# Row transposes of the second list inside units 46 to 48, pads from unit 38, fewer identity products, router weights forward, a woven end

## The diff under test

1. `FILL_FIRST` goes from 30 to 15 and `FILL_LAST` from 16 to 7.
2. In step 7 the router weights of batch 6 stand three to four slots earlier on DVE, and ACT does a `silu` on one column (`warm`) before `down_read` of the last slot, which brings the table load with it.
3. At the border, the row transposes of unit 48 stand in unit 46, those of 49 in 47, and those of 50 and 51 in 48; the same on ACT. PE's read of the list's experts (`load_pack`) stands after unit 46.
4. The pads' addresses are computed in step 8 and no longer with the last table, and the pads are loaded at units 38 to 41. SP's order becomes W42 p p W43 p p W44 p p W45 p p W46, rows 48 to 51, W47 W48, rows 52 to 55, W49 W50.
5. At the end, batch 5 goes to DVE and ACT as batches 0 to 4 do, and PE adds only batches 6 and 7. Batches 4 and 5 are applied by DVE's `c_out`, and ACT normalizes only batches 2 and 3. The results are loaded at units 58, 59, 60, 62 and 63, the first strands of DVE's adds stand in unit 60, the first squares in unit 61. The small operations of a root are woven with the adds or the outputs of another batch, and the order of the stores is 0, 1, 2, 4, 5, 6, 3.

```diff
+BORDER_ROWS = {N1 - 3: (), N1 - 2: (N1,), N1 - 1: (N1 + 1,), N1: (N1 + 2, N1 + 3)}
+BORDER_PACK = N1 - 2
...
-C_GROUPS = ((0, 1), (1, 2), (3, 2))
+C_GROUPS = ((0, 1), (1, 2), (3, 2), (5, 1))
...
-STORES = (0, 1, 2, 5, 3, 6, 4)
+STORES = (0, 1, 2, 4, 5, 6, 3)
...
-FILL_FIRST = 30
-FILL_LAST = 16
+FILL_FIRST = 15
+FILL_LAST = 7
...
-LAST_ROWS_AT = (3, 5)
-C_LOAD_AT = (58, 59, 61, 62, 64)
-C_STRANDS = {61: 3, 62: 3, 63: 2, 64: 3, 65: 3, 66: 3, 67: 3, 68: 2, 69: 4, 70: 1}
-SQUARES_AT = {63: 5, 64: 5, 65: 6, 66: 4, 67: 4, 68: 4, 69: 4}
+LAST_ROWS_AT = (2, 4)
+C_LOAD_AT = (58, 59, 60, 62, 63)
+C_STRANDS = {60: 3, 61: 3, 62: 3, 63: 3, 64: 3, 65: 3, 66: 2, 67: 4, 68: 3, 69: 3, 70: 2}
+SQUARES_AT = {61: 2, 62: 4, 63: 4, 64: 4, 65: 4, 66: 4, 67: 5, 68: 5, 69: 4, 70: 4}
 QUARTERS = 4
-SUMMED = B - 3
-PADS_AT = (40, 41, 42, 43)
+SUMMED = B - 2
+BY_UNITS = 5
+PADS_AT = (38, 39, 40, 41)
+L_PADS_AT = (82, 83, 84)
...
-E_WEIGHTS_AT = (84, 85, 86, 87, 88)
+E_WEIGHTS_AT = (81, 82, 83, 84, 85)
...
+        def rows_before(n):
+
+            return BORDER_ROWS.get(n, range(n + X_AHEAD, min(n + X_AHEAD + 1, UNITS)))
...
-                if n + X_AHEAD < (N1 if n < N1 else UNITS):
-                    transpose_x(n + X_AHEAD)
+                for row in rows_before(n):
+                    transpose_x(row)
...
+                if n == BORDER_PACK:
+                    load_pack(LISTS)
...
+                        if s == B - 1:
+                            A(warm[:, :], minus1[:, 0:1], ACT.Silu)
                         down_read(i - DOWN_AFTER)
...
+            def weave(a, z):
+
+                for _ in itertools.zip_longest(a, z):
+                    yield
...
             def last_stage():
 
                 yield from c_adds(0)
                 yield from c_adds(1)
...
+                yield from c_adds(2)
+                yield from weave(c_scale(0), itertools.chain(c_adds(3), c_adds(4)))
+                yield from routed_out(0)
                 yield from c_scale(1)
                 yield True
...
+                yield from routed_out(1)
+                yield from weave(c_scale(2), c_adds(5))
                 yield from c_add_out(2)
...
+                yield from weave(c_scale(3), routed_out(4))
+                dv.wait_ge(sq_done, 1)
+                yield from weave(own_root(B - 2, range(NT)), routed_out(5))
+                yield from summed_out(B - 2)
+                yield from c_add_out(3)
+                first, second = range(NT // 2), range(NT // 2, NT)
+                dv.wait_ge(sq_done, 2)
+                yield from own_root(B - 1, first)
+                dv.wait_ge(sq_done, 3)
+                yield from weave(own_root(B - 1, second), summed_out(B - 1, first))
+                yield from summed_out(B - 1, second)
```

More of the change, by code:

```diff
@@ L62 @@
 ALONE_UNIT = (B - MIX) * QU
-C_GROUPS = ((0, 1), (1, 2), (3, 2))
+C_GROUPS = ((0, 1), (1, 2), (3, 2), (5, 1))
 FUSED = 2
-C_OUT_AT = 3
-STORES = (0, 1, 2, 5, 3, 6, 4)
+STORES = (0, 1, 2, 4, 5, 6, 3)
 X1_TILES = {2: range(0, 2), 3: range(2, 5), 4: range(5, 6), 5: range(6, 8)}
@@ L433, in sum_banks @@
         def sum_banks(b):
-            return ((bank_g[1], bank_t[0]), (bank_g[0], bank_p[0]), (bank_h[0], bank_p[1], bank_t[1], bank_h[1]))[b - SUMMED]
+            return ((bank_g[0], bank_p[0]), (bank_h[0], bank_p[1], bank_t[1], bank_h[1]))[b - SUMMED]
         def summed(b, t):
@@ L604, in _ @@
             y_landed(SECOND_DONE)
-            for b in range(SUMMED, B - 1):
+            for b in range(BY_UNITS, B - 1):
                 load_pair(b)
@@ L1048, in _ @@
                 plain(LISTS - 1, n, e)
-            load_pack(LISTS)
-            for i in range(X_AHEAD):
-                transpose_x(N1 + i)
+                if n == BORDER_PACK:
+                    load_pack(LISTS)
             for n in range(N1, UNITS):
@@ L1319, in squares, with plain @@
                         ins.then_inc(sq_done, 1)
-            def plain(n, z):
-                if n + X_AHEAD < z:
-                    x_of(n + X_AHEAD)
+            def plain(n):
+                for row in rows_before(n):
+                    x_of(row)
                 silu_of(slot_of(n))
@@ L1336, in _ @@
             for n in range(PLAIN_UNIT, N1):
-                plain(n, N1)
-            for i in range(X_AHEAD):
-                x_of(N1 + i)
+                plain(n)
             for n in range(N1, UNITS):
-                plain(n, UNITS)
+                plain(n)
                 for _ in range(SQUARES_AT.get(n, 0)):
@@ L1346, in _ @@
             act.wait_ge(hid_sb, PLAIN + UNITS - PLAIN_UNIT)
+            for _ in range(BY_UNITS * NT - sum(SQUARES_AT.values())):
+                next(pieces)
+            c_norm(2)
             for _ in pieces:
                 pass
-            c_norm(2)
             squares(SUMMED)
@@ L1352, in _ @@
             squares(SUMMED + 1)
-            c_norm(4)
-            squares(SUMMED + 2)
         @block.vector
@@ L1792, in table, with pads @@
                 yield from numbers(j * QU, (j + 1) * QU)
+            def pads():
+                wait(cnt_at[0])
+                c = inc(v.tensor_tensor(pad_f[:, :], cnt[:, :], region[:, :], ALU.add))
+                yield
+                wait(c)
+                v.tensor_copy(pad_i[:, :], pad_f[:, :]).then_inc(pads_ready, 1)
+                yield
             def last_table():
                 wait(cnt_at[0])
-                inc(v.tensor_tensor(pad_f[:, :], cnt[:, :], region[:, :], ALU.add))
                 inc(v.tensor_scalar(tl_i[:, 0:NE], cnt4[:, :], float(W - 1), None, ALU.add))
@@ L1802, in last_table @@
                 wait(c)
-                v.tensor_copy(pad_i[:, :], pad_f[:, :]).then_inc(pads_ready, 1)
                 c = inc(v.tensor_scalar(tl_s[:, :], tl_i[:, :], 8, None, ALU.arith_shift_right))
@@ L1879, in mixed @@
                         (slots(s - 1, 1 - par), M_SLOTS_AT if early else L_SLOTS_AT),
-                        (weights(s - 1, 1 - par) if s >= B - 1 else nothing(), E_WEIGHTS_AT if early else L_WEIGHTS_AT)]
+                        (weights(s - 1, 1 - par) if s >= B - 1 else nothing(), E_WEIGHTS_AT if early else L_WEIGHTS_AT),
+                        (nothing() if early else pads(), L_PADS_AT)]
                 spine = main(s, par)
@@ L1982, in routed_sum, with own_root, routed_out, summed_out @@
                 return kept(b, (NT + t) * E, (NT + t + 1) * E)
+            def weave(a, z):
+                for _ in itertools.zip_longest(a, z):
+                    yield
+            def own_root(b, tiles):
+                t = slice(tiles.start, tiles.stop)
+                yield from root(r_t[:, b - SUMMED, t], sq[:, b, t], ve[:, t], nt_[:, t])
+            def routed_out(b):
+                g = [b >= first for first, _ in C_GROUPS].count(True) - 1
+                at = (b - C_GROUPS[g][0]) * NT
+                return c_out(b, r_c[:, g, at:at + NT], functools.partial(routed_sum, b))
+            def summed_out(b, tiles=range(NT)):
+                return c_out(b, r_t[:, b - SUMMED, :], functools.partial(summed, b), tiles)
             def last_stage():
```

23 lines of the change are left out of this document (removed).

## The program it belongs to

```python
x = x + layernorm(attention(layernorm(x)))        # linear attention, 16 heads of 8
x = x + layernorm(ffn(layernorm(x)))

# ffn, on rows xf:
xn = (xf - mu) * rsqrt(var + 1e-5) * ln_scale + ln_bias
probs = softmax(xn @ gate_w.T)                    # 8 experts
w = the two largest of a row, divided by their sum (one-hot weights)
out = swiglu(xf, sWg, sWu, sWd)                   # shared expert, INTER 256
for e in range(8):
    out = out + w[:, e] * swiglu(xf, Wg[e], Wu[e], Wd[e])
```

## Baseline

| | |
|---|---|
| median of 3 runs | 501.37 us (501.34 to 502.7) |
| profiled execution | 503.69 us |
| span of it | 501.6 us, mean granted PE clock 0.985 |
| PE busy | 446.8 us (89%) |
| DVE, ACT, POOL busy | 320.3, 304.9, 268.7 us |

### Its profile

The page is one execution under the profiler, slowest core; times in us unless marked ns, Lnnn a source line. Parts: engine busy times, 40 slices in busy tenths (PEclk is TensorE's granted clock), DMA queues, the critical chain, the costliest instruction groups (busy, mean ns, idle before and its releaser), DMA issues.

```text
span 501.6 us, 9824 instructions
## 1 busy us (share of the span) xinstructions
PE 446.8 (89%) x2614; PEld 360.3 (72%) x2614; DVE 320.3 (64%) x1471; ACT 304.9 (61%) x843; POOL 268.7 (54%) x325
## 2 busy tenths in 40 slices
PE   5879988789879998999899989999999799989991
PEld 3649666566667777777777777688689589978841
DVE  5596887978587358736863586468528213238876
ACT  5553877869744675477447844654655345538891
POOL 4000017356276317771777177757777777777730
PEclk9999999999999999999999999999999889999998
DMA  7882001141442423252325332543167677679748
GB/s 238 273 314 73 2 0 61 35 122 59 114 113 81 134 74 121 79 161 83 108 92 160 87 120 82 165 136 107 56 195 230 170 230 210 185 273 418 260 114 327
DMA packets 41848, 73.46 MB, mean 146 GB/s; under 512 B 8801, under 2 KB 23650, under 8 KB 40770
## 3 DMA queue, kind: packets, MB, share of 16 engines
q1 hardware_dynamic: 33154, 54.07, 35.3%
q0 software_dynamic: 8640, 18.76, 10.6%
HBM read 45.41 MB, written 27.39 MB: 145 GB/s over the span
## 4 chain that ended last, share of the span: by engine, by line
PE 55%; DVE 17%; ACT 10%; SPq 5%; issue 5%; DMA 4%; POOL 3%; DVEq 0%; POOLq 0%
PE bank_g L910 8%; PE bank_h L910 7%; PE bank_h L935 7%; PE bank_p L910 3%; PE bank_g L918 3%; PE bank_h L945 3%; PE bank_h L918 3%; POOL slots_dram L677 2%; PE bank_h L849 2%; DMA wgu_slots<-wgu_dram 2%; PE bank_p L725 2%; DVE keep L1513 2%; DVE st_r L1406 2%; PE bank_t L832 2%; PE bank_t L935 2%
## 5 line engine op out<-in xcount | busy, mean ns | idle before, releaser
L677 POOL DMA_INDIRECT slots_dram<-u_rows,slot_i x128 | 123.8, 967 | 157.1 <-DVE u_rows L1651 120.2
L687 POOL DMA_INDIRECT routed_dram<-pair_rows,yi x142 | 139.4, 982 | 49.7 <-issue 36.3
L1481 DVE TENSOR_TENSOR hid_s<-act_s,bank_h 128x512 f32<-128x512 f32 x68 | 46.5, 684 | 82.6 <-PE bank_h L910 53.6
L935 PEld LDWEIGHTS bank_h<-wdn,hid_s 128*128 128x128 f32 x408 | 53.3, 192 | 16.8 <-issue 15.3
L910 PE MATMUL bank_h<-xbT,wgu_slots 128*128 128x256 f32 x224 | 58.9, 386 | 2.8 <-DVE hid_s L1481 2.8
L910 PE MATMUL bank_g<-xbT,wgu_slots 128*128 128x256 f32 x224 | 59.2, 387 | 1.2 <-DMA wgu_slots<-wgu_dram 0.9
L1227 ACT ACTIVATE pair_rows<-bank_h,yw 128x128 f32<-128x128 f32 x102 | 31.9, 364 | 46.2 <-PE bank_h L935 46.0
L935 PE MATMUL bank_h<-wdn,hid_s 128*128 x408 | 54.3, 276 | 4.2 <-ACT pair_rows L1227 2.9
L1108 ACT ACTIVATE act_s<-bank_g 128x512 f32<-128x512 f32 x68 | 40.4, 594 | 22.6 <-PE bank_g L918 12.6
L910 PEld LDWEIGHTS bank_h<-xbT,wgu_slots 128*128 128x128 f32 x224 | 42.5, 192 | 10.8 <-DVE hid_s L1481 5.1
L910 PEld LDWEIGHTS bank_g<-xbT,wgu_slots 128*128 128x128 f32 x224 | 38.7, 193 | 5.8 <-DMA wgu_slots<-wgu_dram 1.5
(11 more groups left out here) (348 smaller groups left out, 980.9 us busy)
## 6 DMA issues: line engine op xcount, KB each, us to landing
wgu_slots<-wgu_dram SPq DMA_DIRECT2D x71, 256.0 KB
wgu_slots<-slots_dram SPq DMA_DIRECT2D x36, 144.0 KB, 2.5
xb<-slots_dram SPq DMA_DIRECT2D x35, 144.0 KB, 2.5
keep<-in_L_attn_x SPq DMA_DIRECT2D x8, 512.0 KB, 4.0
work<-routed_dram SPq DMA_DIRECT2D x4, 1024.0 KB, 6.6
out_dram<-keep SPq DMA_DIRECT2D x7, 512.0 KB, 6.7
routed_dram<-pair_rows,yi POOLq DMA_INDIRECT x142, 2.7
wgu_dram<-keep SPq DMA_DIRECT2D x2, 1024.0 KB, 5.5
```

Of the source, the lines that this page charges most:

```text
L677: g.indirect_dma_start(slots_dram, bass.IndirectOffsetOnAxis(ap=slot_i[k % 2][:, c * NT + t:c * NT + t + 1], axis=0), u_row[k % 2][:, t, : ...
L687: g.indirect_dma_start(routed_dram, bass.IndirectOffsetOnAxis(ap=yi[:, h % (2 * YB), at:at + 1], axis=0), yb[h % YB][:, at, :], None).then ...
L935: last = mm(y_bank(n)[:, t * E:(t + 1) * E], hid[:, k % RING, c * W + t * P:c * W + (t + 1) * P], wdn[:, ds(e, 1), c * E:(c + 1) * E].rear ...
L1481: v.tensor_tensor(hid[:, k % RING, :], act_g[k % (RING if k >= PLAIN else 2)], up_bank(k)[:, :], ALU.mult).then_inc(hid_sb, 1)
```

## Timing with the edit

Change in run time: -1.1%.

The changed kernel takes 496.54 us in the median of 4 runs (496.53 to 498.18), beside 502.03 us of the kernel before in the same series (501.34 to 502.74, 4 runs): ratio 0.9894, 95% interval 0.9861 to 0.9926. So it is faster by 1.1 to 1.2%, 5.3 to 6.2 us; forecast were 6.4, and a time of 495.0. The profiled execution took 496.54 us with a span of 494.8, 6.8 less than the one of before (503.69 us, 1.7 above its median).

The account below looks back on a forecast made before the run. No engine was taken as the bound everywhere (PE 55% of the chain). 2.9 (step 1), 1.75 (step 7 to last product) and 1.8 (end) were summed to 6.4, so 501.37 became 495.0 us; range 491.5 to 499.0.

Parts of the forecast that it names:

- rival C: Units 46, 47 and 61: new waits take what border and units 58 to 70 would gain; 498.0 us, chance 0.18.
- Fill of step 1: Step 1: with 15 fill calls PE's transposes start when DVE's u is ready, at 45.71; gain 2.9 us.
- rival E: Steps 1 and 8, units 46 and 47: fewer identity products let PE's clock fall; slower, 504.6 us, chance 0.04.
- Table load: End of step 7: silu's table load fits into ACT's idle time ahead of y_of; gain 1.1 us.
- Weights forward: Step 7: earlier router weights let POOL's row scatters begin 4.2 us earlier; no gain by itself, the border needs it.
- Fill of step 8: Step 8: 7 fill calls take 2.0 us less, 1.3 remain because of DVE's u, 0.9 arrive.
- Border: Units 42 to 50: SP's issue of 24 DMAs stays the limit; 2.5 us earlier in all, 0.5 from the border.
- Units 58 to 70: DMA-bound stage up to DVE's last product: POOL's 4.2 carries over to the first pair; 1.75 us, bounds 1 and 4.
- End: Behind the last product: weaving and fewer waits outweigh four added adds of batch 5; gain 1.8 us, bounds 0 and 3.0.

Follow-up runs that it names:

- e5: Changed kernel with the router weights of batch 6 back in their old DVE slots, table load still forward: 500.89 us, ratio 0.9975.
- e10: Kernel before with only the router weights of batch 6 moved earlier on DVE in step 7: 499.2 against 502.29 us, ratio 0.9933.
- e9: The changed kernel run once more, nothing edited: 496.14 us, ratio 0.9876.
- e2: Changed kernel with 16 instead of 7 identity products in step 8, as before: 496.78 us, ratio 0.9915.
- e6: Changed kernel with the whole old end: batch 5 summed on PE, old loads, adds, squares and stores, no weaving: 496.54 us, ratio 0.9884.
- e8: Changed kernel with 22 identity products on PE ahead of the last pair's sums: 498.12 us, ratio 0.9911.
- e11: Changed kernel with DVE's first adds behind the product of unit 61 and ACT's first squares in unit 62: 496.31 us, ratio 0.9879.
- e1: Kernel before with only 15 instead of 30 identity products in step 1: 499.22 against 501.56 us, ratio 0.9954.
- e7: Changed kernel with the border's row loads two by two between the weights in SP's queue: 497.26 us, ratio 0.9905.
- e12: Changed kernel with 11 identity products in step 8, row loads two by two, and 22 products ahead of the last sums: 496.48 us, ratio 0.9905.

## Review

### Why the prediction was right, and which terms were not

The sign and the range were right, and the time came within 1.6 us: 495.0 forecast, 496.54 and 496.14 measured, in the first series halfway to rival C (498.0). That the sum came so near is in part luck, since terms failed in both directions. By its own terms:

- **Fill of step 1 (2.9).** Right: 2.7 in the trace, 2.3 alone in time. PE's clock was 1.00 from 30 to 60 us in every trace, so E's mechanism was absent at this place.
- **Table load (1.1).** Right in kind, 0.8 in size: DVE's product of unit 31 gained 0.76 beyond what had come before (329.19 to 324.50, of which 3.93 were there at the product ahead of it). In e5, which has the load forward without the weights, it gained 0.76 as well, in e10, the other way round, nothing. What ends DVE's wait there is now PE's up product and no longer silu, and that leaves 0.8 of the 1.28 and not 1.1.
- **Weights forward (POOL 4.2 earlier, "no gain by itself; the border needs it").** POOL's start was right: 8.08 earlier, of which 3.93 had come before. The second half of the sentence is the step that failed. Alone the weights gave 3.1 us (e10), and without them the changed kernel kept 0.9975 (e5). The path is POOL's chain of 110 us up to the first pair, which SP loads only when POOL's results have landed. It needs no new border; the units limit it only where POOL catches up with them (unit 52). The prediction had this path itself, in units 58 to 70, where "POOL's 4.2 carries over" to the pair, but took 1.75 of it for all parts together and 4 only as a bound.
- **Fill of step 8 (0.9).** Failed in the trace: units 36 to 40 gained 4.26 where the first products of step 8 had gained 4.81, 0.55 less, since PE ran at 0.50 for 2.80 us. The clock fell so in five of the nine traces with 7 products, as rival E feared, and between a trace where it falls and one where it holds lie 1.2 to 2.8 us. The rule that the prediction set against the change (the Trainium skill, "TensorE: Matmul & The Clock Gate", HAM oscillation) is that gaps in PE's work bring its clock down. The traces agree that the clock can fall here; that the missing products are the cause is not shown, as it also fell with 16 (e10).
- **Border (0.5).** Its sign depends on the execution. In the first trace unit 50 lost 0.4 from unit 40 on (4.28 to 3.86) and its gate stood at 404.83, not at the forecast 403.3; in the second trace of the same kernel (e9) it gained 0.9, and over the seven traces with this border (changed, e2, e5, e6, e8, e9, e11) the mean is a gain of 0.5. All this is against one trace of before; of two others with the old border e1 lost 0.95 there and e10 gained 0.2. Unit 47 waits 2.40 us for its weights behind four row loads, as rival C had it. In the end this wait cost nothing that shows: e7 takes it away and is no faster.
- **Units 58 to 70 (1.75 for all from step 7 on).** Beyond step 1 the last product gained 2.6 (5.30 less 2.67). Half of that, 1.26, came between steps 3 and 4, where the change does nothing: the stretch from the first product to the thirteenth took 87.4 us in the profiled execution of before and 85.9 in e10, whose code is the same there. What is left, 1.4, is near the term, and the first pair comes earlier by POOL's chain.
- **End (1.8).** The net is missing. (In its sum 18 operations at half of 0.20 are 1.8, written as 1.9.) 1.0 was gained behind the last product (26.05 to 25.07), and with PE at full clock 1.9 to 2.1 (e8, e12); but "PE's 6 products are off the path" was wrong: they had kept PE busy until the last pair came, and without them its sums ran at half clock. And ahead of it 0.9 us or more was lost: with the new loads and adds the last product comes 32.5 to 33.1 behind the first pair (34.2 in e11), with the old ones 30.6 to 31.6 (before, e1, e6, e10). In time the net is nothing (e6); which of the two edits ahead costs it stays open, since e11 moved only the adds and lost time at half clock.

So the total came out because what the end lacked the weights gave. The two parts alone, 0.9954 (e1) and 0.9933 (e10), multiply to 0.9887, which lies between the two ratios of the whole change (0.9894 and 0.9876): the other parts together add nothing that can be measured.

### What to carry to other kernels

Where an engine issues DMAs one behind the other for a hundred microseconds, look at what starts that chain and what waits at its end: here three small operations placed ahead of one product were worth more than a rebuilt border. A wait taken from PE can be worth nothing when a later stage waits for something else; compare the instants behind that stage, not the waits. Before work is taken off PE, see what follows its idle time: the next products may run at half clock.

### What the runs showed of the hardware that was not expected

The clock of PE does not follow from the instructions of a stretch alone: the same instructions of step 8 ran at 1.00 from 340 to 352 us in four traces and at a mean of 0.72 to 0.86 in five. After 4.26 us without work four sums of the last pair took 6.9 us; after 5.07 us of identity products and a wait of 0.78 they ran at full clock. The Trainium skill, "TensorE: Matmul & The Clock Gate", HAM oscillation, says that a wait of PE lets its clock fall and that dense work keeps it up; these rows of the end agree. And traces of single executions differ by 1.3 to 1.5 us in stages that no edit touched, as much as most of these edits are worth.
